# Wide attention loop of a decoder layer: maxima by halves in three PSUM banks, row sums among the small products, loads on ScalarE's queue, the inverse root on GpSimd, buffers of its own for the last chunk

## The chip, the cores and the metric

One Trainium2 chip, one core. Time is the device time of one execution in microseconds, the median of several runs; a profiled execution has a trace besides. Engines are named as in the profile: PE is TensorE, PEld its weight load, DVE VectorE, ACT ScalarE, POOL GpSimd, SP SyncE (which only issues transfers here).

## What is computed

A decoder layer on x of 4 x 1024 x 256 (float32): self-attention with three parts, layer norm, cross-attention with a bias by distance, layer norm, a mixture of eight experts, layer norm. The change is in the second and third part of the self-attention and the norm behind it. In the reference's words:

```python
causal_ctx = _mha(hidden, hidden, ca_Win, ca_bin, ca_Wout, ca_bout, 4)      # 4 heads of 64
ctx = ctx * (1.0 - 0.7) + causal_ctx * 0.7                                  # ctx: 16 narrow heads
meta_ctx = _mha(ctx, ctx, mc_Win, mc_bin, mc_Wout, mc_bout, 4)              # 4 heads of 64
ctx = ctx * (1.0 - META_W) + meta_ctx * META_W
x = layernorm(x + ctx @ Wo + bo)                                            # no gain, no offset
q = x @ Wq_cross + bq_cross                                                 # for the stage behind
# _mha: scores = q k / sqrt(64), softmax over 1024 keys, times v, times Wout, plus bout
```

## The kernel before

The program runs its stages one after the other. `wide_attentions` (L675 to L1478) is the third: both wide attentions in one loop, "joint" small products that mix the causal context and make the second attention's q, k and v, and "norm" small products that end in the layer norm and the cross-attention's query.

The loop has 16 groups of 16 steps, 256 in all. A group is a pair of heads (HP = 2) of one batch and one attention; groups 0 to 7 are the causal attention, 8 to 15 the second. In a step TensorE makes for each head of the pair 128 keys x 512 queries of scores in `pst` (two matmuls, L1169 and L1171; the second adds the negative row maximum through an extra row of `qs1`), ScalarE takes the exponential into the ring `probs` of four (L1315), VectorE adds head 0's and GpSimd head 1's exponentials into `sums` (L1062), and in odd steps TensorE multiplies two steps' exponentials by the values into `pacc` (L1150). The first eight steps of a group are the first half of the queries, a block; ScalarE copies `pacc` out, TensorE multiplies `sums` by ones into `pden` (`row_sums`, L1161), VectorE copies that into `evd` (L1349) in step 10 or 2, after that step's maxima and addition, and SyncE stores both (`store`).

The row maxima are made a group ahead: 16 units a group, each 128 queries x 1024 keys, two matmuls into the two banks of `pm` (L1135), then one reduction by VectorE (L1329). TensorE begins a unit when the preceding one is reduced (`mx_done`); the first eight units of all alternate between `pm` and `pg`. After eight units VectorE negates and transposes the maxima (`finish`), and SyncE takes them through DRAM into a row of `qs1` (`max_row`).

Small products run between steps by a written plan: `JOINT` and `NORM` name the step, counted from `begin(kind, c)`, in which TensorE makes each (`glue`). There are 8 chunks c of 512 tokens; joint chunk c runs in group c + 2, norm chunk c in group c + 10, the last one 8 steps (LAG) after the loop's end. All small products share the two banks of `pg` in turn: product u waits until u - 2 is taken (`pg_free`). VectorE answers a product in the step after (`answer`), at the head of that step and ahead of its maxima; ScalarE follows two steps after (`follow`). wide and narrow spread reciprocals of row sums over partitions; mix is the product with Wout; query and value are the second attention's; out is Wo with the residual and `bn_stats`; turn transposes the normed tokens. A product of float32 operands is three matmuls of their high and low parts (`mm3`, L48): cna and cnb, za and zb are these parts, cna and za by ScalarE (L1281, L1296), cnb by VectorE (L1451), zb by GpSimd (L1114). `deviations` (two steps after the last out) ends in 14 dependent operations of VectorE on 128x4, a Newton iteration for the inverse root; `normalise` (a step later) uses them. Query's two halves go to `ab`, a ring of two (ABR), which SyncE stores: ScalarE writes query q only when q - 2 has landed (`ab_out`).

SyncE works through one written order: per group the store of the second block before, then a wait for the products with the values, the seven loads of the groups ahead (two `load1`, four `load0`, one `loadv`, 512 KB each), stores and loads of the small products, `max_row` for each half, `store` of the first block, the stores of query, and `prepare`, which loads what the next chunk's wide needs. `prepare` for the last chunk waits, like the others, until its buffers `c64` and `a` are free.

## Time and profile before

| | us |
|---|---|
| median of 3 runs | 3330.87 (3330.83 to 3337.92) |
| the profiled execution | 3336.02 |
| its span, first to last instruction | 3334.3 |
| loop of the wide attentions, first to last exponential | 1107.5 to 2084.3 |

The span starts at the first instruction; all times of the views are counted from it. Engines overlap, so the busy shares of the page don't add up. A view of waits names for each instruction what ended its engine's idle time. PEclk is the granted clock as a share of 2.4 GHz, the mean of a stretch.

### The profile page before, as it was taken

The numbers are of one execution on the slowest core, as the hardware profiler recorded it, in microseconds if no ns is written. First come the engines' busy times: TensorE is split into PE (matmuls) and PEld (weight loads), VectorE is DVE, ScalarE is ACT, GpSimd is POOL, SyncE is SP. The second block draws the span as 40 slices with busy tenths as digits, with TensorE's granted clock in tenths as the row PEclk, the third lists the DMA queues.
The fourth block names the chain that finished last, engine by engine and source line by source line (L and its number), as shares of the span: only waits on it lengthen the run. The fifth ranks groups of instructions, "written<-read, shape, count | busy, mean of one in ns | idle before, by whom it ended". The sixth has DMA issues, their size and how long they took to land. (4 is left out here: it accounts for less than half of the span.)

```text
span 3334.3 us, 45606 instructions
## 1 busy us (share of the span) xinstructions
PE 2819.1 (85%) x14080; PEld 1809.9 (54%) x14081; DVE 2095.9 (63%) x2906; ACT 1395.2 (42%) x2432; POOL 965.4 (29%) x834
## 2 busy tenths in 40 slices
PE   7959999999998698988988889448888447699996
PEld 6734445545453345555544445346556336688885
DVE  5658877777773577776768887445555565233337
ACT  2306666666666243443433344114333212233335
POOL 4465620000000253343334444160000115433322
PEclk9969999999999799999999999769998678899998
DMA  6899973443520554454454442266565322313423
GB/s 229 304 230 289 272 178 54 66 67 52 75 42 27 129 120 134 120 148 140 124 142 119 112 113 73 86 131 88 86 88 77 95 90 87 137 63 130 166 95 127
DMA packets 243971, 409.04 MB, mean 123 GB/s; under 512 B 38687, under 2 KB 139143, under 8 KB 242503
## 3 DMA queue, kind: packets, MB, share of 16 engines
q1 hardware_dynamic: 215847, 323.35, 41.4%
q0 software_dynamic: 23712, 79.14, 7.0%
q10 hardware_dynamic: 4224, 4.19, 0.5%
q8 instruction: 101, 1.65, 0.2%
q14 instruction: 87, 0.71, 0.1%
HBM read 231.46 MB, written 175.12 MB: 122 GB/s over the span
## 5 line engine op out<-in xcount | busy, mean ns | idle before, releaser
L623 DVE TENSOR_REDUCE an_m<-an_psm 128x1 f32<-128x1024 f32 x512 | 604.4, 1220 | 186.6 <-PE an_psm L547 185.5
L603 ACT ACTIVATE an_probs<-an_pst 128x512 f32<-128x512 f32 x1024 | 533.1, 604 | 256.0 <-PE an_pst L574 255.7
L1315 ACT ACTIVATE wj_probs<-wj_pst 128x512 f32<-128x512 f32 x512 | 299.2, 597 | 459.6 <-PE wj_pst L1171 459.1
L1062 POOL TENSOR_TENSOR wj_sums<-wj_sums,wj_probs 128x512 f32<-128x512 f32 x192 | 285.4, 1486 | 422.7 <-ACT wj_probs L1315 422.3
L547 PE MATMUL an_psm<-an_ks,an_qs 127*128 127x512 f32 x1024 | 366.5, 442 | 39.5 <-DMA an_vs<-scr_v 30.8
L1329 DVE TENSOR_REDUCE wj_m<-wj_pm 128x1 f32<-128x1024 f32 x252 | 306.9, 1218 | 76.5 <-PE wj_pm L1135 74.3
L574 PE MATMUL an_pst<-an_qs,an_ks 128*128 128x512 f32 x1024 | 337.0, 407 | 10.1 <-issue 5.6
L547 PEld LDWEIGHTS an_psm<-an_ks,an_qs 127*128 127x128 f32 x1024 | 179.6, 198 | 274.2 <-issue 207.3
L559 PE MATMUL an_pacc<-an_probs,an_vs 128*32 128x512 f32 x2048 | 272.7, 604 | 11.3 <-ACT an_probs L603 11.0
L1150 PE MATMUL wj_pacc<-wj_probs,wj_vs 128*64 128x512 f32 x1024 | 261.6, 634 | 0.0
L574 PEld LDWEIGHTS an_pst<-an_qs,an_ks 128*128 128x128 f32 x1024 | 192.5, 189 | 121.0 <-ACT an_probs L603 69.4
L1135 PE MATMUL wj_pm<-wj_ks,wj_qs 128*128 128x512 f32 x504 | 178.7, 438 | 90.3 <-DVE wj_m L1329 73.2
L1169 PE MATMUL wj_pst<-wj_qs,wj_ks 128*128 128x512 f32 x512 | 216.5, 423 | 25.4 <-ACT wj_probs L1315 19.1
L1171 PE MATMUL wj_pst<-wj_qs,wj_ks 128*128 128x512 f32 x512 | 208.4, 407 | 0.0
L2339 DVE TENSOR_REDUCE ac_mneg<-ac_psm 128x4 f32<-128x616 f32 x128 | 102.6, 801 | 136.5 <-PE ac_psm L2249 136.5
L1062 DVE TENSOR_TENSOR wj_sums<-wj_sums,wj_probs 128x512 f32<-128x512 f32 x192 | 183.6, 956 | 3.6 <-ACT wj_probs L1315 3.3
L1079 POOL MEMSET wj_qs<- 64x2048 f32 x2 | 3.5, 1797 | 616.7 <-DMA scr_xs<-an_blank 616.7
L2891 DVE TENSOR_TENSOR ex_hid<-ex_gated,ex_pu 128x512 f32<-128x512 f32 x103 | 70.9, 688 | 165.8 <-PE ex_pu L48 165.1
L1135 PEld LDWEIGHTS wj_pm<-wj_ks,wj_qs 128*128 128x128 f32 x504 | 92.3, 200 | 149.2 <-DVE wj_m L1329 116.4
L2321 ACT ACTIVATE ac_probs<-ac_pst 128x1024 f32<-128x1024 f32 x64 | 65.5, 1024 | 240.9 <-PE ac_pst L2268 240.9
L1169 PEld LDWEIGHTS wj_pst<-wj_qs,wj_ks 128*128 128x128 f32 x512 | 100.2, 196 | 93.7 <-issue 43.0
L2268 PE MATMUL ac_pst<-ac_qs,ac_ks 128*128 128x512 f32 x256 | 102.7, 443 | 47.8 <-DMA ac_qs<-scr_xm 47.6
(376 smaller groups left out, 5448.5 us busy)
## 6 DMA issues: line engine op xcount, KB each, us to landing
ew_w<-scr_ws SPq DMA_DIRECT2D x10, 3072.0 KB, 13.9
scr_ws<-an_wpair POOLq DMA_DIRECT2D x27, 1024.0 KB, 6.1
an_qs<-scr_q SPq DMA_DIRECT2D x64, 256.0 KB, 11.7
an_ks<-scr_k SPq DMA_DIRECT2D x64, 256.0 KB, 13.1
ac_qs<-scr_xq SPq DMA_DIRECT2D x64, 256.0 KB, 7.7
wj_qs<-scr_cq SPq DMA_DIRECT2D x24, 512.0 KB, 8.8
wj_ks<-scr_ck SPq DMA_DIRECT2D x24, 512.0 KB, 10.6
wj_qs<-scr_mq SPq DMA_DIRECT2D x24, 512.0 KB, 9.1
```

The costliest lines, as they stand in the source:

```text
L547: last = pe.matmul(psm[:, n % 2, kh], qs[0:MROW, slot, j, q0:q0 + P], ks[0:MROW, slot, j, kh * CH:(kh + 1) * CH], start=True, stop=True)
L559: last = pe.matmul(pacc[j * AH:(j + 1) * AH], vs[:, slot, kc, j * AH:(j + 1) * AH], probs[:, s % 2, j], start=(kc == 0), stop=(kc == KC - 1))
L574: pe.matmul(pst[:, n % RING], ks[:, g, j, kc * P:(kc + 1) * P], qs[:, g, j, qh * CH:(qh + 1) * CH], start=True, stop=True).then_inc(st_rea ...
L603: act.activation(probs[:, s % 2, j], pst[:, (GH * s + j) % RING], ACT.Exp, scale=HD ** -0.5).then_inc(exp_done, 1)
L623: dve.tensor_reduce(m1[:, hq, col:col + 1], psm[:, n % 2], AX.XY, ALU.max).then_inc(mx_done, 1)
L1062: eng.tensor_tensor(sums[:, x % CPB, j], earlier, probs[:, s % RING, j], ALU.add).then_inc(sum_done[j], 1)
L1135: last = pe.matmul(dst[:, kh], qs0[:, slot, j, q0:q0 + P], ks0[:, slot, j, kh * CH:(kh + 1) * CH], start=True, stop=True)
L1150: last = pe.matmul(pacc[j * BHD:(j + 1) * BHD], vs[:, slot, kc, j * BHD:(j + 1) * BHD], probs[:, s % RING, j], start=(kc == 0), stop=(kc = ...
L1169: pe.matmul(pst[:, j], ks0[:, G % SLOT, j, kc * P:(kc + 1) * P], qs0[:, G % SLOT, j, qh * CH:(qh + 1) * CH], start=True, stop=False)
L1171: pe.matmul(pst[:, j], ks1[:, G % 2, j, kc * P:(kc + 1) * P], qs1[:, G % 2, j, qh * CH:(qh + 1) * CH], start=False, stop=True).then_inc(st ...
L1315: act.activation(probs[:, x % RING, j], pst[:, j], ACT.Exp, scale=BHD ** -0.5).then_inc(exp_done, 1)
L1329: dve.tensor_reduce(m1[:, hq, col:col + 1], src[:], AX.XY, ALU.max).then_inc(mx_done, 1)
```

## The change

- Maxima by halves. `pm` has three banks (MB). Each of a unit's two matmuls signals by itself and waits only until its bank is reduced; VectorE reduces 512 columns at a time into two columns of `m1` and combines them in `finish`. `pg` has no part in this any more.
- Row sums. `pden`, `row_sums` and VectorE's `copy_out` go; "sums" becomes a small product of kind "attend" in `pg`, in steps 1 and 9, first in its step's list, and VectorE answers it in the next step with the others.
- Order on VectorE in a step: answers, maxima, addition, then `deviations` (a step earlier than before), the low half cnb (a step after the answer), `normalise`.
- The plan: wide, narrow, mix, query and value of the joint chunks and wide of the norm chunks a step later, turn a step later; LAG 7. Lists keep the order in which chunks and kinds are gone through.
- Inverse root. `slopes` on GpSimd, 18 dependent operations, in the step after `deviations`, behind that step's addition; `normalise` waits for it (`rstd_done`).
- Loads. The seven loads of a group move from SyncE to ScalarE, from group 1 on: behind the exponentials of steps 2 and 4 (`load1`), 6 to 12 (`load0`), 14 (`loadv`). SyncE keeps those at the start.
- Tail. The last norm chunk has its own buffers (`final`), in parts of the loop's buffers that are free by then, so its loads and ScalarE's copies wait for the loop's end and not for the chunk before.

```diff
+        MB = 3
+        LAG = 7
...
-        pm = k.ps("pm", [P, 2, CH])
+        pm = k.ps("pm", [P, MB, CH])
         pg = k.ps("pg", [P, 2, CH])
-        pacc, pden = k.ps("pacc", [P, CH]), k.ps("pden", [P, CH])
+        pacc = k.ps("pacc", [P, CH])
...
-        JOINT = dict(wide=(1, 1), narrow=(2, 2), mix=(4, 5), query=(8, 9, 10, 11), value=(12, 13, 14, 15))
-        NORM = dict(wide=(1, 1), mix=(5, 6), out=(9, 10, 11, 12), turn=(15, 16), query=(19, 20))
+        JOINT = dict(wide=(2, 2), narrow=(3, 3), mix=(5, 6), query=(9, 10, 11, 12), value=(13, 14, 15, 16))
+        NORM = dict(wide=(2, 2), mix=(5, 6), out=(9, 10, 11, 12), turn=(16, 17), query=(19, 20))
...
-        for x in work:
-
-            work[x].sort(key=lambda u: (u[2] + (NCH if u[0] == "norm" else 0), u[1] != "wide", u[3]))
+        for x in range(BLOCKS):
+            work.setdefault(KC * (x + 1) + 1, []).insert(0, ("attend", "sums", x, 0))
...
+        usual = Buffers(c64[:], a[:], cna[:], cnb[:], za[:], zb[:], v64[:], x1[:], ab[:])
+        final = Buffers(spare_v[:, 0].rearrange("p (k n) -> p k n", k=KH), spare_v[:, 1].rearrange("p (k n) -> p k n", k=KH),
+                        *split(qs0[:, 2]), *split(ks0[:, 2]),
+                        spare_p[:, 0:NT * H].rearrange("p (t h) -> p t h", t=NT), spare_p[:, NT * H:2 * NT * H].rearrange("p (t h) -> p t h", t=NT),
+                        spare_p[:, 4 * CH:8 * CH].rearrange("p (r a n) -> p r a n", r=ABR, a=2))
+
+        def buffers(kind, c):
+
+            return final if (kind, c) == ("norm", NCH - 1) else usual
...
-                    if G + 1 < NGR:
-
-                        sp.wait_ge(pv_done, NSTEP * G)
-                        if G > 0:
-                            load1(G + 1)
-                    if G + 2 < NGR:
-                        load0(G + 2)
-                        loadv(G + 2)
...
-                if number(kind, c):
+                if u is final:
+                    sp.wait_ge(pv_done, STEPS)
+                elif number(kind, c):
...
+            def slopes(c):
+
+                pool.wait_ge(mv_done, NT * c + NT)
+                if c:
+                    pool.wait_ge(x1_done, NT * c)
+                link(pool.tensor_scalar(ve[:], mv[:, :, 1], EPS, None, ALU.add))
+                link(pool.tensor_scalar(rstd[:].bitcast(I32), ve[:].bitcast(I32), -0.5, float(0x5f3759df), ALU.mult, ALU.add))
+                for _ in range(4):
+                    link(pool.tensor_tensor(half[:], rstd[:], rstd[:], ALU.mult))
+                    link(pool.tensor_tensor(half[:], half[:], ve[:], ALU.mult))
+                    link(pool.tensor_scalar(half[:], half[:], -0.5, 1.5, ALU.mult, ALU.add))
+                    link(pool.tensor_tensor(rstd[:], rstd[:], half[:], ALU.mult))
+                pool.sem_inc(rstd_done, 1)
...
+                    part = 2 * (NM * G + n) + kh
+                    if part >= MB:
+
+                        pe.wait_ge(mx_done, part - MB + 1)
+                    pe.matmul(pm[:, part % MB], qs0[:, slot, j, q0:q0 + P], ks0[:, slot, j, kh * CH:(kh + 1) * CH],
+                              start=True, stop=True).then_inc(mx_ready, 1)
...
+                if what == "sums":
+                    for j in range(HP):
+                        pe.wait_ge(sum_done[j], (KC - 1) * (c + 1))
+                    for j in range(HP):
+                        last = pe.matmul(dst[j * ONES:(j + 1) * ONES], ones[:], sums[:, c % CPB, j], start=True, stop=True)
+                    last.then_inc(pg_ready, 1)
...
+                    G, s = divmod(x, NSTEP)
+                    if G and s == 2:
+
+                        act.wait_ge(pv_done, NSTEP * G)
+                    if G and s in (2, 4) and G + 1 < NGR:
+                        load1(act, G + 1, s // 2 - 1)
+                    if G and G + 2 < NGR:
+                        if s == 6:
+                            needs(act, G + 2)
+                        if s in (6, 8, 10, 12):
+                            load0(act, G + 2, s // 2 - 3)
+                        if s == 14:
+                            loadv(act, G + 2)
...
-                src = pg if N < HALF and n % 2 else pm
-                dve.tensor_reduce(m1[:, hq, col:col + 1], src[:], AX.XY, ALU.max).then_inc(mx_done, 1)
+                for kh in range(2):
+                    part = 2 * (NM * G + n) + kh
+                    dve.wait_ge(mx_ready, part + 1)
+                    dve.tensor_reduce(m1[:, hq, kh, col:col + 1], pm[:, part % MB], AX.X, ALU.max).then_inc(mx_done, 1)
                 if n % HALF == HALF - 1:
                     finish(G, hq)
 
             def finish(G, hq):
 
-                dve.wait_ge(mx_done, NM * G + (hq + 1) * HALF)
-                dve.tensor_scalar(mneg[:, 0:HP * NT], m1[:, hq], -1.0, None, ALU.mult).then_inc(m_chain, 1)
-                dve.wait_ge(m_chain, 2 * (CPB * G + hq) + 1)
+                dve.wait_ge(mx_done, 2 * (NM * G + (hq + 1) * HALF))
+                dve.tensor_tensor(m1[:, hq, 0], m1[:, hq, 0], m1[:, hq, 1], ALU.max).then_inc(m_chain, 1)
...
-                for kind, what, c, n in at(x - 2):
-                    if what == "out" and n == NT - 1:
-                        deviations(c)
-                for kind, what, c, n in at(x - 3):
-                    if what == "wide":
-                        i = number(kind, c)
-                        dve.wait_ge(cna_done, KH * i + n + 1)
-                        dve.tensor_tensor(cnb[:, n], c64[:, n], cna[:, n].bitcast(F32), ALU.subtract).then_inc(cnb_done, 1)
-                    if what == "out" and n == NT - 1:
-                        normalise(c)
                 if x < STEPS:
                     G, s = divmod(x, NSTEP)
                     for ahead, n in (divmod(n, NM) for n in units(G, s)):
                         maxima(G + ahead, n)
                     add_up(dve, 0, x)
-                    if x % KC == 2 and x > KC:
-                        copy_out(x // KC - 1)
-                elif x == STEPS:
-                    copy_out(BLOCKS - 1)
+                for kind, what, c, n in at(x - 1):
+                    if what == "out" and n == NT - 1:
+                        deviations(c)
+                for kind, what, c, n in at(x - 2):
+                    if what == "wide":
+                        i = number(kind, c)
+                        u = buffers(kind, c)
+                        dve.wait_ge(cna_done, KH * i + n + 1)
+                        dve.tensor_tensor(u.cnb[:, n], u.c64[:, n], u.cna[:, n].bitcast(F32), ALU.subtract).then_inc(cnb_done, 1)
+                for kind, what, c, n in at(x - 3):
+                    if what == "out" and n == NT - 1:
+                        normalise(c)
```

## Rows read from the trace of the kernel before

**Rows 1.** Page, first part: busy us, share of the span, instructions.
```profile
PE 2819.1 (85%) x14080; PEld 1809.9 (54%) x14081; DVE 2095.9 (63%) x2906; ACT 1395.2 (42%) x2432; POOL 965.4 (29%) x834
```

**Rows 2.** Windows view: length; PE, PEld, DVE, ACT, POOL busy (instructions); PEclk, DMA share, GB/s.
```profile
1107.50:1173.00 65.50, 53.51 (x174) 25.27 (x174) 43.78 (x53) 19.32 (x34) 25.64 (x28) 0.87 0.55 125
1173.00:1219.50 46.50, 43.18 (x170) 20.31 (x169) 35.33 (x45) 19.59 (x35) 29.09 (x20) 1.00 0.52 126
1219.50:1723.30 503.80, 455.08 (x1857) 261.11 (x1856) 366.35 (x456) 203.40 (x352) 186.57 (x128) 0.96 0.51 135
1282.20:1344.70 62.50, 56.26 (x233) 32.23 (x232) 45.74 (x59) 25.39 (x45) 23.38 (x16) 0.97 0.51 137
1723.30:1793.00 69.70, 54.00 (x211) 29.03 (x210) 48.38 (x79) 23.49 (x41) 33.16 (x31) 0.90 0.42 105
1793.00:2042.00 249.00, 218.08 (x905) 121.10 (x904) 210.13 (x324) 100.96 (x177) 104.66 (x68) 0.95 0.42 109
1854.10:1915.30 61.20, 53.47 (x228) 29.70 (x228) 52.31 (x81) 25.30 (x46) 26.22 (x17) 0.97 0.47 123
2084.30:2165.20 80.90, 41.22 (x154) 27.93 (x150) 37.82 (x100) 15.25 (x25) 10.98 (x7) 0.73 0.26 89
```

**Rows 3.** Waits of PE: us, times, longest; groups 3 (three rows), 12, 10.
```profile
PE wj_pm L1135 <- DVE wj_m L1329: 2.4, 4, 0.9
PE wj_pst L1169 <- ACT wj_probs L1315: 2.3, 1, 2.3
PE wj_pg L48 <- POOL wj_zb L1114: 0.9, 1, 0.9
PE wj_pm L1135 <- DVE wj_m L1329: 7.7, 5, 4.0
PE wj_pm L1135 <- DVE wj_m L1329: 8.5, 5, 4.2
```

**Rows 4.** Timeline, group 3: start, us, what [idle before, ended by].
```profile
1310.36 1.35 SPq L865 DMA_DIRECT2D scr_cm<-wj_mrows  x4
...
1322.97 0.67 DVE L1349 COPY wj_evd<-wj_pden 64x512 f32<-64x512 f32 x1
...
1324.66 0.98 SPq L938 DMA_DIRECT2D scr_mq<-wj_ab  x2
...
1327.77 0.69 ACT L1268 ACTIVATE wj_ab<-wj_pg,wj_bias 128x512 fp32r<-128x512 f32 x1 [6.64 <-DMA scr_mq<-wj_ab]
```

**Rows 5.** Lines view by shape, whole span: reductions of VectorE (busy, mean ns).
```profile
L1329 DVE TENSOR_REDUCE wj_m<-wj_pm 128x1 f32<-128x1024 f32 x252 | 306.9, 1218 | 76.5 <-PE wj_pm L1135 74.3 <-DVE wj_rstd L1413 0.3
...
L2339 DVE TENSOR_REDUCE ac_mneg<-ac_psm 128x4 f32<-128x616 f32 x128 | 102.6, 801 | 136.5 <-PE ac_psm L2249 136.5
```

**Rows 6.** Lines L1413, L1062, L1089 one by one: ns min/median/max, first and last start.
```profile
L1413 DVE SCALAR_TENSOR_TENSOR wj_rstd<-wj_half,wj_rstd x32: 161/164/1216, 1782.7 to 2151.1; 128x4 f32<-128x4 f32 x32
...
L1062 POOL TENSOR_TENSOR wj_sums<-wj_sums,wj_probs x192: 1260/1296/2108, 1118.1 to 2084.4; 128x512 f32<-128x512 f32 x192
L1062 DVE TENSOR_TENSOR wj_sums<-wj_sums,wj_probs x192: 670/684/1835, 1120.7 to 2088.4; 128x512 f32<-128x512 f32 x192
...
L1089 POOL TENSOR_SCALAR wj_bo<-wj_boraw x1: 235/235/235, 1156.8 to 1156.8; 128x2 f32<-128x2 f32 x1
```

**Rows 7.** Waits of VectorE: group 3, then group 12.
```profile
DVE wj_ab L1372 <- ACT wj_ab L1268: 8.6, 3, 4.9
...
DVE wj_m L1329 <- PE wj_pm L1135: 1.3, 3, 0.8
```

**Rows 8.** DMA issues: KB each, us to landing; then one line of ScalarE.
```profile
wj_ks<-scr_mk SPq DMA_DIRECT2D x24, 512.0 KB, 11.2
...
in_xt<-in_x_dram ACTq DMA_DIRECT2D x8, 512.0 KB, 4.9
...
L266 ACTq DMA_DIRECT2D in_xt<-in_x_dram x8: 384/384/523, 1.9 to 139.0; - x8
```

**Rows 9.** Timeline, tail.
```profile
2107.16 0.18 DVE L1428 TENSOR_TENSOR wj_recip<-wj_rden,wj_recip 128x16 f32<-128x16 f32 x1
...
2110.93 1.10 SPq L909 DMA_DIRECT2D scr_rwide<-wj_recip  x2
...
2136.58 2.37 POOL L1117 TENSOR_TENSOR wj_v<-wj_v,wj_obias 128x1024 f32<-128x1024 f32 x1
```

More of the change, by code:

```diff
@@ L1 @@
+from collections import namedtuple
 from contextlib import ExitStack
@@ new lines, in needs, with load0 @@
+        def needs(eng, G):
+            if G >= NKIND:
+                c = CPB * (G % NKIND // NP) + CPB
+                for r in range(ABR):
+                    eng.wait_ge(ab_out[r], 16 * 4 * c // ABR)
+                eng.wait_ge(mv_out, 16 * c)
+        def load0(eng, G, n):
+            m, g = source(G)
+            dst, name, r, part = ((qs0, "q", 0, 0), (ks0, "k", 0, 0), (qs0, "q", 1, 0), (ks0, "k", 1, 1))[n]
+            eng.dma_start(dst[r * BHD:(r + 1) * BHD, G % SLOT].bitcast(F32),
+                          scr[m + name][part, g * P:(g + 1) * P].rearrange("(j d) n -> d j n", j=HP)).then_inc(loaded0[G % SLOT], 16)
@@ L923, in load_residual @@
             def load_residual(c):
-                if c:
+                u = buffers("norm", c)
+                if u is final:
+                    sp.wait_ge(pv_done, STEPS)
+                elif c:
                     sp.wait_ge(pg_free, past("norm", "out", c - 1, NT - 1))
@@ L1076, in split_weights, with link @@
                 pool.tensor_tensor(w[:, 1, kh, part], src[:, kh, part], w[:, 0, kh, part].bitcast(F32), ALU.subtract).then_inc(w_lo, 1)
+            links = [0]
+            def link(instruction):
+                instruction.then_inc(chain, 1)
+                links[0] += 1
+                pool.wait_ge(chain, links[0])
+            def slopes(c):
[10 more added lines that the diff above has]
+                pool.sem_inc(rstd_done, 1)
             for slot in range(2):
@@ L1152, in values @@
                     last.then_inc(pv_done, 1)
-            def row_sums(x):
-                for j in range(HP):
-                    pe.wait_ge(sum_done[j], (KC - 1) * (x + 1))
-                if x:
-                    pe.wait_ge(den_out, x)
-                for j in range(HP):
-                    last = pe.matmul(pden[j * ONES:(j + 1) * ONES], ones[:], sums[:, x % CPB, j], start=True, stop=True)
-                last.then_inc(den_ready, 1)
             def scores(G, s, j):
@@ L1195, in glue @@
                 i = number(kind, c)
+                b = buffers(kind, c)
                 if u >= 2:
                     pe.wait_ge(pg_free, u - 1)
-                if what == "wide":
+                if what == "sums":
[4 more added lines that the diff above has]
+                    last.then_inc(pg_ready, 1)
+                elif what == "wide":
                     pe.wait_ge(sel_done, 2)
@@ L1354, in answer @@
                 i = number(kind, c)
+                b = buffers(kind, c)
                 src = pg[:, u % 2]
                 dve.wait_ge(pg_ready, u + 1)
-                if what == "wide":
-                    dve.wait_ge(c_in, 16 * i + 16)
-                    dve.tensor_tensor(c64[:, n], c64[:, n], src, ALU.mult).then_inc(pg_free, 1)
+                if what == "sums":
+                    if c >= CPB:
+                        dve.wait_ge(ev_out[c % CPB], 48 * (c // CPB))
+                    dve.tensor_copy(evd[:, c % CPB], src[0:HP * ONES]).then_inc(pg_free, 1)
+                elif what == "wide":
+                    dve.wait_ge(*((c_last, 16) if b is final else (c_in, 16 * i + 16)))
+                    dve.tensor_tensor(b.c64[:, n], b.c64[:, n], src, ALU.mult).then_inc(pg_free, 1)
                 elif what == "narrow":
@@ L1392, in answer @@
                     dve.tensor_tensor(xb[:, n], src, xa[:, n].bitcast(F32), ALU.subtract).then_inc(pg_free, 1)
-            links = [0]
-            def link(instruction):
-                instruction.then_inc(chain, 1)
-                links[0] += 1
-                dve.wait_ge(chain, links[0])
             def deviations(c):
                 dve.wait_ge(stats_done, NT * c + NT)
+                if c:
+                    dve.wait_ge(x1_done, NT * c)
                 for n in range(NT):
                     dve.bn_aggr(mv[:, n], stats[:, n]).then_inc(mv_done, 1)
-                dve.wait_ge(mv_done, NT * c + NT)
-                link(dve.tensor_scalar(ve[:], mv[:, :, 1], EPS, None, ALU.add))
-                link(dve.tensor_scalar(rstd[:].bitcast(I32), ve[:].bitcast(I32), -0.5, float(0x5f3759df), ALU.mult, ALU.add))
-                for _ in range(4):
-                    link(dve.tensor_tensor(half[:], rstd[:], rstd[:], ALU.mult))
-                    link(dve.scalar_tensor_tensor(out=half[:], in0=half[:], scalar=-0.5, in1=ve[:], op0=ALU.mult, op1=ALU.mult))
-                    link(dve.scalar_tensor_tensor(out=rstd[:], in0=half[:], scalar=1.5, in1=rstd[:], op0=ALU.add, op1=ALU.mult))
             def normalise(c):
+                dve.wait_ge(rstd_done, c + 1)
+                x1 = buffers("norm", c).x1
                 for n in range(NT):
```

173 lines of the change are left out of this document (81 added, 92 removed).

## The prediction, made before the changed kernel was seen

> **What bounds the kernel now.** The first part of the page [rows 1] gives averages over the whole span. The change touches one stage, so I went from there to the windows view, cut at the groups of the wide loop [rows 2]: a group is 16 steps, and the bounds are the starts of every 32nd exponential (L1315). Group 0 lasts 65.5 us; group 1, without small products, 46.5. Groups 2 to 9, with the joint small products, last 503.8/8 = 62.98 on average, and group 3 (1282.20:1344.70) stands for them. Group 10 lasts 69.7. Groups 11 to 14, with the norm products, last 249.0/4 = 62.25, and group 12 (1854.10:1915.30) stands for them. From the last exponential to the last store it is 80.9 us.
>
> TensorE fills the loop, but not to the brim: it is busy 56.26 of 62.5 us in group 3 and 53.47 of 61.2 in group 12. The waits view of the same windows says for what it waits [rows 3]: in group 3 2.4 us for VectorE's maxima, 2.3 for an exponential, 0.9 for a half of a split operand; in group 12 7.7 for maxima alone; in group 10 8.5 for maxima. In groups 0 and 1 its idle time is 12.0 and 3.3 us [rows 2], and there it has no other partner. The granted clock is 0.97 in groups 3 and 12, 1.00 in group 1, 0.87 in group 0: some stretches ran at 1.2 GHz in place of 2.4, and 3% of a group is 1.9 us. Without waits and at the full clock TensorE would need 62.5 - 6.2 - 1.9 = 54.4 us for group 3 and 61.2 - 7.7 - 1.8 = 51.7 for group 12. VectorE is busy 45.74 and 52.31 us there [rows 2]: in the norm groups it is already the fuller engine.
>
> The 2.3 us has its cause far off, which the timeline shows [rows 4]. ScalarE stands idle for 6.64 us until 1327.77, before query 2, whose buffer must first be stored from query 0. SyncE issues that store only at 1324.66, behind the store of the row sums, and VectorE copies those (L1349) only at 1322.97, behind the maximum and the addition of step 10.
>
> **The change part by part.**
>
> Maxima in halves. One reduction of 1024 columns takes 1218 ns, one of 616 takes 801 [rows 5]: 417 ns for 408 columns, 1.02 each. A half of 512 is then 801 - 104 x 1.02 = 695 ns, an estimate, and two are 1390: +0.17 us per unit. Sixteen units add 2.75 us of VectorE to a group, the combining operation on 8 columns, twice, 0.33 at the 164 ns of a small operation [rows 6]: 3.1. In return TensorE need not wait for the whole of the preceding unit: with three banks it writes a unit's first half while the preceding one's second half is still being reduced.
>
> Row sums in the ring of small products. Matmuls and copy stay and fall into the same steps (1 and 9), but VectorE copies at the head of step 10 with the other answers, no longer behind the maximum (1.22 us) and the addition (0.68 to 1.84 [rows 6]). Query also moves a step later. From query 0's product to query 2's lie two steps, 2 x 62.98/16 = 7.9 us. Query 0's two halves (about 1.5), the store of the sums (0.9) and the store with its landing (1324.66 to 1327.77, 3.1 [rows 4]) come to 5.5. So I strike ScalarE's wait, and with it TensorE's 2.3 us. If SyncE is not free by then, the wait is back: rival C.
>
> Wide, mix and narrow move a step later, and the second half of the split behind the addition. That puts a step between an operand and its product and takes away the 0.9 us and its like. What is late next is VectorE's own queue.
>
> Joint groups. VectorE: 45.74 + 3.1 = 48.8 busy; of its idle 16.8, 8.6 (waits for ScalarE's query [rows 7]) and some 2.4 at maxima go, and 5.8 stay: 54.6. TensorE needs 54.4. Two engines so equally full still wait for each other; I leave the 2.4 us that TensorE waits for maxima today and take 56.9. Bounds: 54.4, and 60.3 if these waits grow with the longer halves. Eight groups: 8 x (62.98 - 56.9) = 48.6.
>
> Inverse root on GpSimd. VectorE loses 14 links per chunk, of 164 ns and up to 1216 [rows 6]: about 3.3 us with one stretched. GpSimd gets 18; a small operation on 128x2 took it 235 ns [rows 6], and with the wait between links I take 0.3 each: 5.4 us. Bounds: 18 x 0.2 = 3.6, and 18 x 1.2 = 21.6 if every link is stretched like VectorE's worst. Behind the chain on GpSimd is queued its addition of step 15, wanted two steps later by the row sums; there is time. On VectorE the four normalisations now wait for the chain, and TensorE's turn product for them. GpSimd can start after its addition of step 14 (1.3 to 2.1 us [rows 6]); VectorE reaches the normalisations after maximum, finish and addition of step 15, some 5 us later. The chain costs it 0 to 2 us; I add 0.9.
>
> What stretches these links shows in the additions: one and the same shape takes VectorE 670 to 1835 ns and GpSimd 1260 to 2108 [rows 6]. The Trainium skill, SBUF — State Buffer, section "Who interferes with whom", has the rule: a VectorE operation with two inputs in SBUF contends with a GpSimd operation that reads SBUF, because its second input comes through the interface that they share, while a reduction never contends. By that rule a link can be held up by an addition but not by maxima, which are most of VectorE's time: it speaks for the lower part of my bounds, and for rival E only where additions crowd.
>
> Norm groups. VectorE: 52.31 - 3.3 + 3.1 = 52.1 busy. It is idle 8.9 now; 1.3 of that at maxima [rows 7] and 0.5 between links go. At most 7.1 stay (59.2, with the chain 60.1), at least some 2 if TensorE runs ahead and products are ready when VectorE comes. I take 6.0 + 0.9: 59.0. Four groups: 4 x (62.25 - 59.0) = 13.0. Bounds 54.4 and 62.
>
> Group 0: less the 12.0 idle, plus 24 units x 0.17 = 4.1, less some 2 of clock: gain 9.9 (4 to 16). The eight units ahead of it run at VectorE's pace: -1.4. Group 1: 3.3. Group 10: 8.5 less a kept 2.5, 6.0; the rest of its idle time is where it meets the norm weights, which come no earlier. Group 15 has no maxima: 0.
>
> Loads on ScalarE's queue. Seven issues per group leave SyncE and stand behind exponentials of even steps. A ScalarE issue of 512 KB took 0.38 us [rows 8], and the engine is busy 25.4 of 62.5 [rows 2]: 0. The last load of scores' operands is issued in step 12 and wanted in step 16, some 10 us later. On ScalarE's queue, one at a time, a load landed in 4.9 us, in SyncE's burst in 11.2 [rows 8]. I take the first, 0, with 1 us per group as the other end.
>
> Tail. The last chunk's reciprocals are ready at 2107.34 and stored only from 2110.93, because SyncE stands before loads into buffers still in use; its residual sum ends at 2138.95 [rows 9]. With buffers of its own the first gains 3.5 us. The second then ends at some 2134, though the preceding chunk's chain now stands before it on GpSimd: 4.9. The last chunk's own chain is 2.6 longer. That leaves 2.3 at least, up to 9 if the earlier copy of the sums carries through: I take 6.
>
> **Sum.** 48.6 + 13.0 + 9.9 - 1.4 + 3.3 + 6.0 + 0 + 6 = 85.4. The profiled execution took 3336.02 us (span 3334.3), 5.15 above the median of the runs, 3330.87. 3336.0 - 85.4 = 3250.6, against the median 3245.
>
> **Rivals.** B, VectorE becomes the bound: the halves' 3.1 us eat what the third bank gives. Joint groups lose the 2.3 us and the clock's 1.9, little else (60.3); norm groups nothing; group 0 4, group 10 2, tail 6, start -1.4: 8 x 2.7 + 10.6 = 32, 3299. For it: 52.1 us busy in norm groups. Against: group 1, where VectorE is busy 35 of 46.5 and TensorE still waits 3.3, which is latency and not load.
> C, query 0's store stays late: joint groups keep 2.3 + 1.9, 8 x 4.2 = 34 less gain, 3279. For it: the exchange of the maxima row, which starts at 1310.36 [rows 4], holds SyncE for some 8 us just before. Against: 2.4 us of margin.
> D, third bank and early copy suffice fully: joint and norm groups at 54.4, tail, groups 0 and 10 at their better ends: 20 + 18 + 9 = 47 more, 3198.
> E, slower: each link on GpSimd waits out a VectorE operation, 1.2 us in place of 0.3. VectorE then stands before the normalisations and TensorE before the turn, 15 us more in each of 8 chunks: +120, 3365. It outweighs the gain from a chain of 17 us on (85.4/8 = 10.7 above the 6.4 that is covered). For it: links of 1216. Against: the median link on VectorE is 164 [rows 6].
>
> **How the numbers follow.** Chances: forecast 0.54, B 0.13, C 0.15, D 0.10, E 0.08. The forecast's own bounds (joint groups 2 us each way, norm groups 2.5, group 0 6, tail 4, not all on one side) are 3220 to 3270. The range is to hold it, C, most of B and part of D: 3205 to 3297. A measurement of this kernel tells about 0.2%, 7 us, from no change. Forecast, C, D and B are faster, less 0.03 for a B with a half stretched chain, which is the same: 0.89; E is slower: 0.08.
>
> **What would show it.** Right: groups 2 to 9 at 55 to 59 us with no wait of ScalarE for the query's store, halves of 0.69 us, under 3 us of TensorE's waits for maxima in a joint group, norm groups at 57 to 61, a chain of 4 to 7 us, a tail of 72 to 79. Wrong: halves above 0.8 us, a wait for loaded operands at the head of a group, a chain above 15 us, norm groups above 62.

## The result, and the profile after

| | median us | lowest to highest | runs |
|---|---|---|---|
| before | 3333.80 | 3329.66 to 3341.11 | 8 |
| after | 3253.19 | 3244.48 to 3264.17 | 8 |

The ratio is 0.9757, 95% interval 0.9741 to 0.9773: 80.6 us, against a forecast of 85.4. The profiled execution took 3256.35 us, its span 3254.6. The page's first part, answering to [rows 1]:

```profile
PE 2787.9 (86%) x14080; PEld 1809.6 (56%) x14081; DVE 2088.6 (64%) x3082; ACT 1402.0 (43%) x2432; POOL 996.2 (31%) x978
```

VectorE and ScalarE are as busy as before; TensorE, for the same 14080 instructions, 31 us less. The windows view, cut at the same places of the loop as [rows 2] (groups 0, 1, 2 to 9, 3, 10, 11 to 14, 12, then 15, which the rows of before left out, and the tail), columns as there:

```profile
1110.11:1168.77 58.66, 48.47 (x174) 25.29 (x174) 45.94 (x77) 19.32 (x33) 22.63 (x26) 0.87 0.61 139
1168.77:1214.09 45.32, 43.21 (x169) 20.65 (x168) 37.54 (x62) 20.20 (x35) 28.60 (x22) 0.96 0.47 119
1214.09:1648.58 434.49, 426.12 (x1851) 252.03 (x1850) 368.43 (x603) 207.37 (x352) 188.26 (x128) 1.00 0.57 158
1268.99:1323.18 54.19, 53.26 (x233) 31.62 (x232) 45.99 (x76) 25.93 (x44) 23.52 (x16) 1.00 0.60 158
1648.58:1711.02 62.44, 52.08 (x213) 29.18 (x212) 46.55 (x76) 23.55 (x41) 33.47 (x36) 0.89 0.44 115
1711.02:1950.07 239.05, 212.69 (x905) 122.88 (x904) 201.03 (x341) 102.43 (x176) 120.34 (x141) 0.96 0.41 114
1771.35:1830.58 59.23, 52.64 (x227) 30.61 (x226) 50.25 (x86) 25.66 (x45) 30.12 (x36) 0.97 0.46 126
1950.07:2003.96 53.89, 44.84 (x188) 23.77 (x188) 29.18 (x48) 24.09 (x44) 26.73 (x30) 0.94 0.22 70
2003.96:2083.10 79.14, 41.57 (x154) 28.79 (x150) 34.42 (x66) 15.32 (x26) 22.06 (x61) 0.73 0.27 91
```

| stretch | before | forecast | after |
|---|---|---|---|
| first maxima to first exponential | 17.6 | 19.0 | 16.9 |
| group 0 | 65.5 | 55.6 | 58.7 |
| group 1 | 46.5 | 43.2 | 45.3 |
| groups 2 to 9 | 503.8 | 455.2 | 434.5 |
| group 10 | 69.7 | 63.7 | 62.4 |
| groups 11 to 14 | 249.0 | 236.0 | 239.1 |
| group 15 | 42.3 | 42.3 | 53.9 |
| tail | 80.9 | 74.9 | 79.1 |

These differences sum to 85.4 us, by chance the forecast to the digit; the rest of the two profiled executions is 5.7 us longer, in code that the change leaves alone. The table shows that two large errors cancel: the joint groups gave 69.3 us where I had 48.6, and groups 10 to 15, taken together, 5.6 (361.0 to 355.4) where I had 19.0. That the whole came within 5 us of the forecast is luck.

Where the time went is read from TensorE's waits (us, times, longest). Of before, groups 2 to 9, then 11 to 15 (1793.02:2084.30):

```profile
PE wj_pst L1169 <- ACT wj_probs L1315: 18.4, 8, 2.4
PE wj_pm L1135 <- DVE wj_m L1329: 17.6, 32, 0.9
PE wj_pg L48 <- POOL wj_zb L1114: 7.1, 8, 0.9
PE wj_pg L48 <- DVE wj_cnb L1451: 5.6, 8, 0.7
...
PE wj_pm L1135 <- DVE wj_m L1329: 30.9, 20, 4.0
```

Of after, the same groups (1214.09:1648.58, then 1711.02:2003.96):

```profile
PE wj_pg L49 <- DVE wj_cnb L1502: 4.8, 8, 0.6
PE wj_pm L1183 <- DVE wj_m L1383: 3.0, 9, 0.3
...
PE wj_pg L1271 <- DVE wj_x L1462: 28.1, 5, 6.0
PE wj_pm L1183 <- DVE wj_m L1383: 1.4, 4, 0.3
```

In the joint groups 48.7 us of waits became some 8, and TensorE's busy time fell from 455.1 to 426.1 us: 40 and 29 us make the 69.3. The mean granted clock rose from 0.96 to 1.00, which stands for some 20 of the 29 (0.04 of 503.8 us, an estimate). Of the other 9, some 4, an estimate as well, belong to the waits themselves: a product right behind a wait took 0.50 us where others took 0.40 (those for the maxima in before, at the full clock), and 56 waits became 18. Some 2 are six records that the view of after lacks (1851 for 1857), and the rest stays open. A joint group now lasts 54.3 us, close to the 54.4 that I had worked out as TensorE's own need, with 1.0 us of waits still in it. In groups 11 to 15 30.9 us of waits for maxima became 28.1 of waits for the turn product (L1271): the wait changed its name and nothing else. Group 12's start shows it (timeline: start, us, what, [idle before, ended by]):

```profile
1768.08 1.66 POOL L1087 TENSOR_TENSOR wj_sums<-wj_sums,wj_probs 128x512 f32<-128x512 f32 x1 [2.20 <-ACT wj_probs L1356]
...
1769.82 0.24 POOL L1116 TENSOR_SCALAR wj_ve<-wj_mv 128x4 f32<-128x4 f32 x1
...
1775.00 0.20 POOL L1122 TENSOR_TENSOR wj_rstd<-wj_rstd,wj_half 128x4 f32<-128x4 f32 x1
1775.29 2.33 DVE L1462 TENSOR_SCALAR wj_x<-wj_x,wj_mv,wj_rstd 128x256 f32<-128x256 f32 x4 [2.65 <-POOLq L1123]
1775.44 1.38 POOL L1087 TENSOR_TENSOR wj_sums<-wj_sums,wj_probs 128x512 f32<-128x512 f32 x1 [0.24 <-POOL wj_rstd L1122]
...
1777.76 1.09 PE L1271 MATMUL wj_pg<-all_ident,wj_x 128*128 128x128 f32 x4 [5.52 <-DVE wj_x L1462]
```

GpSimd begins the chain (L1116 to L1122) behind its addition of step 14, at 1769.82, and ends it at 1775.20: 5.4 us, as forecast. VectorE has stood 2.65 us for it and needs 2.33 for four normalisations (L1462), 1.36 of them for one that runs beside GpSimd's addition of step 15, which the chain has also put off; TensorE, which nothing holds up ahead of that any more, has stood 5.52.

### The profile page after: what moved, and what is told of

Its sections match the earlier page's. It is cut to its first block and busy times, and to the rows that moved or that the text cites. A ratio compares the mean times of both kernels' runs of the same rounds, so it can differ in the third digit from the quotient of the medians.

```text
span 3254.6 us, 45964 instructions
## 1 busy us (share of the span) xinstructions
PE 2787.9 (86%) x14080; PEld 1809.6 (56%) x14081; DVE 2088.6 (64%) x3082; ACT 1402.0 (43%) x2432; POOL 996.2 (31%) x978
## 5 line engine op out<-in xcount | busy, mean ns | idle before, releaser
L1087 POOL TENSOR_TENSOR wj_sums<-wj_sums,wj_probs 128x512 f32<-128x512 f32 x192 | 276.1, 1438 | 347.9 <-ACT wj_probs L1356 345.2
L1383 DVE TENSOR_REDUCE wj_m<-wj_pm 128x1 f32<-128x512 f32 x512 | 325.5, 681 | 31.1 <-PE wj_pm L1183 30.9
L1197 PE MATMUL wj_pacc<-wj_probs,wj_vs 128*64 128x512 f32 x1024 | 255.0, 620 | 0.0
L1087 DVE TENSOR_TENSOR wj_sums<-wj_sums,wj_probs 128x512 f32<-128x512 f32 x192 | 170.4, 888 | 8.4 <-ACT wj_probs L1356 8.1
L2364 ACT ACTIVATE ac_probs<-ac_pst 128x1024 f32<-128x1024 f32 x64 | 65.5, 1024 | 244.7 <-PE ac_pst L2311 244.7
L2715 POOL DMA_INDIRECT scr_ys<-ex_yrow,ex_xrow x71 | 69.4, 978 | 230.5 <-ACT ex_yrow L2873 219.9
## 6 DMA issues: line engine op xcount, KB each, us to landing
an_ks<-scr_k SPq DMA_DIRECT2D x64, 256.0 KB, 13.3
```

The costliest lines, as they stand in the source:

```text
L1087: eng.tensor_tensor(sums[:, x % CPB, j], earlier, probs[:, s % RING, j], ALU.add).then_inc(sum_done[j], 1)
L1197: last = pe.matmul(pacc[j * BHD:(j + 1) * BHD], vs[:, slot, kc, j * BHD:(j + 1) * BHD], probs[:, s % RING, j], start=(kc == 0), stop=(kc = ...
L1383: dve.tensor_reduce(m1[:, hq, kh, col:col + 1], pm[:, part % MB], AX.X, ALU.max).then_inc(mx_done, 1)
```

## The experiments

### What carried the joint groups

Whole units again: 1024 columns in two banks, all else as changed.

```diff
-                for kh in range(2):
-                    part = 2 * (NM * G + n) + kh
-                    dve.wait_ge(mx_ready, part + 1)
-                    dve.tensor_reduce(m1[:, hq, kh, col:col + 1], pm[:, part % MB], AX.X, ALU.max).then_inc(mx_done, 1)
+                N = NM * G + n
+                dve.wait_ge(mx_ready, N + 1)
+                dve.tensor_reduce(m1[:, hq, 0, col:col + 1], pm[:, 0:2], AX.XY, ALU.max).then_inc(mx_done, 1)
```

> Maxima of 1024 columns in two banks as before the change, a unit begun when the one before it is reduced; all else as changed. Theory (halves and the third bank carry the joint groups to TensorE's floor of 54.3 us): TensorE's waits for maxima are back, 2.5 to 5 us per joint group (57 to 59), 3 to 6 in groups 0, 10 and 11 to 14: 3290 to 3315 us. Rival (the order on VectorE carries it; whole units take 3.1 us less of VectorE per group): joint groups at 54 to 56, norm groups at 57 to 59, 3240 to 3265 us.

Halves in two banks:

```diff
-        MB = 3
+        MB = 2
```

> Halves of 512 columns stay, with two banks in place of three. Theory (halving is what lets TensorE run ahead): joint groups stay within 1 us of 54.3, total 3253 to 3268 us. Rival (the third bank is what does it): a half's product waits for the reduction two halves before; joint groups at 57 to 59 like whole units, 3285 to 3315 us.

Measured: 3288.27 us (ratio to before 0.9861, 0.9839 to 0.9882) and 3264.47 (0.9799, 0.978 to 0.9817). TensorE's waits in groups 2 to 9, whole units first (1227:1684.2, 457 us), then two banks (1214.2:1659.2, 445 us):

```profile
PE wj_pm L1182 <- DVE wj_m L1382: 20.1, 17, 2.2
```

```profile
PE wj_pm L1183 <- DVE wj_m L1383: 7.2, 9, 1.7
```

20.1 us, 7.2, and 3.0 with three banks; a joint group lasts 57.15, 55.6 and 54.3 us. So 43 of the 81 us come without any halves, and both theories hold in part: halving gives 24 us of the whole time, the third bank 11. The 43 are a lower bound: this run also lacks the alternation between `pm` and `pg` that before had in the first eight units, and its stretch from the first maxima to the first exponential takes 26.6 us, for 17.6 in before, 19.7 with two banks of halves and 16.9 in after. Of the 24 us, 7 are thus won at the start. The whole units measured at 57.15 what I had forecast with the halves (56.9).

VectorE's answers of steps 2 and 10 behind the maxima and the addition:

```diff
+                late = x < STEPS and any(u[1] == "sums" for u in at(x - 1))
+                if not late:
-                for kind, what, c, n in at(x - 1):
-                    answer(kind, what, c, n)
+                    for kind, what, c, n in at(x - 1):
+                        answer(kind, what, c, n)
...
                     add_up(dve, 0, x)
+                if late:
+                    for kind, what, c, n in at(x - 1):
+                        answer(kind, what, c, n)
```

> In steps 2 and 10 of a group VectorE takes the row sums and the other products of the step only behind the maxima and the addition. Theory (the early copy of the sums frees SyncE for query's store in time): ScalarE waits for that store again, TensorE 2 to 3 us per joint group; joint groups at 56 to 58, total 3266 to 3285 us. Rival (query's later step and the freed SyncE queue suffice): joint groups at 54 to 55, 3250 to 3260 us.

The loads back on SyncE:

```diff
                         norm_weights()
+                    if G + 1 < NGR:
+                        sp.wait_ge(pv_done, NSTEP * G)
+                        load_second(G + 1)
+                    if G + 2 < NGR:
+                        needs(sp, G + 2)
+                        load_first(G + 2)
+                        loadv(sp, G + 2)
...
-                    if G and s in (2, 4) and G + 1 < NGR:
-                        load1(act, G + 1, s // 2 - 1)
...
```

> The seven loads of a group go back to SyncE, at the place in its order that they had before the change. Theory (they were hidden before too, and are now): within 4 us of the changed kernel, 3249 to 3258 us. Rival (SyncE's issues and their landing hold up the stores of the sums and of query behind them): ScalarE waits for the store of query, joint groups 1.5 to 3 us longer: 3265 to 3280 us.

Measured: 3314.31 us (0.9957, 0.9941 to 0.9973) and 3257.54 (0.9766, 0.9735 to 0.9798). The first costs 61 us, far over either theory, and not by its mechanism: ScalarE waits for no store. TensorE waits for the bank itself (groups 2 to 9):

```profile
PE wj_pg L49 <- DVE wj_evd L1410: 15.0, 8, 1.9
PE wj_pg L1243 <- DVE wj_evd L1410: 12.1, 8, 1.6
```

Once the sums lie in the ring of two, their copy (L1410) holds up the product after next, 1.9 and 1.5 us a group. The early answer is thus not a gain on top of the ring; it is what the ring costs nothing by. The second is 4 us above the changed kernel, inside the scatter. In its profiled execution two stretches differ more and nearly cancel: the joint groups take 443.2 us for 434.5, with 13.3 us of TensorE's waits for the low half cnb for 4.8, and group 10 takes 56.8 for 62.4. So in the whole time the loads were hidden before and are now, nearly; whether their place costs a joint group 1 us, one execution doesn't show. In before ScalarE waited for query's store in all eight joint groups:

```profile
ACT wj_ab L1268 <- DMA scr_mq<-wj_ab: 53.3, 8, 6.7
```

It doesn't in after, nor in either of these two. Which of the three edits freed it (the early copy, SyncE without the loads, query's later step) is open; with either of the first two undone the others suffice, and query at its old step was not tried. Nor was the plan's other step, that of wide, mix and narrow, taken back by itself.

### What took the norm groups' gain

The inverse root on VectorE again, 14 links behind the aggregation, all else as changed:

```diff
+                dve.wait_ge(mv_done, NT * c + NT)
+                link(dve.tensor_scalar(ve[:], mv[:, :, 1], EPS, None, ALU.add))
+                link(dve.tensor_scalar(rstd[:].bitcast(I32), ve[:].bitcast(I32), -0.5, float(0x5f3759df), ALU.mult, ALU.add))
+                for _ in range(4):
+                    link(dve.tensor_tensor(half[:], rstd[:], rstd[:], ALU.mult))
...
-                dve.wait_ge(rstd_done, c + 1)
```

> The inverse root goes back to VectorE, 14 links straight behind the aggregation; all else stays as changed. Theory (the turn is late because the chain on GpSimd starts only behind the addition of step 14 and takes 5.4 us): TensorE's wait of 5.5 to 6.0 us for the turn product goes, so groups 11 to 15 lose 4 to 6.5 us each and the tail 3 to 8, together 23 to 40: 3213 to 3230 us. Rival (VectorE is the bound of the norm groups): its 3.3 us more per chunk eat that, groups 11 to 14 stay at 59 to 61: 3247 to 3262 us.

The turn later:

```diff
-        LAG = 7
+        LAG = 8
-        NORM = dict(wide=(2, 2), mix=(5, 6), out=(9, 10, 11, 12), turn=(16, 17), query=(19, 20))
+        NORM = dict(wide=(2, 2), mix=(5, 6), out=(9, 10, 11, 12), turn=(17, 18), query=(20, 21))
```

> The inverse root stays on GpSimd; the turn product moves from steps 16 and 17 to 17 and 18, query to 20 and 21, LAG 8. Theory (a question of place alone): a step is some 3.5 us, so of the 5.5 to 6.0 us of TensorE's wait 0 to 2.5 stay; groups 11 to 15 lose 3 to 6 us each, the tail gains 0 to 3: 3225 to 3243 us. Rival (what stands behind the chain moves with it, or VectorE is the bound): groups 11 to 14 stay at 59 to 60, 3250 to 3258 us.

The normalisations later as well:

```diff
-                for kind, what, c, n in at(x - 3):
+                for kind, what, c, n in at(x - 4):
                     if what == "out" and n == NT - 1:
                         normalise(c)
```

> The inverse root stays on GpSimd; VectorE's four normalisations move a step later too, behind the maxima and the addition of step 16, with the turn product in steps 17 and 18, query in 20 and 21, LAG 8. Theory (VectorE itself stands 2.65 us for the chain, and the maxima queued behind it hold TensorE up): the chain ends before VectorE comes to the normalisations, TensorE's 5.3 us for maxima go; groups 11 to 14 at 53 to 57 us, group 15 at 44 to 47: 3215 to 3232 us. Rival (VectorE is simply too full there): groups 11 to 14 stay at 59 to 63: 3245 to 3260 us.

Measured: 3228.31 us (0.9695, 0.9679 to 0.9711), 3256.48 (0.9768, 0.9743 to 0.9793) and 3231.40 (0.9696, 0.967 to 0.9722). TensorE's waits in groups 11 to 15 of each; the chain on VectorE first (277.5 us in all):

```profile
PE wj_pm L1159 <- DVE wj_m L1359: 16.6, 8, 3.2
PE wj_pg L1247 <- DVE wj_x L1452: 1.9, 1, 1.9
```

the turn later (305.6 us):

```profile
PE wj_pm L1183 <- DVE wj_m L1383: 27.2, 8, 5.3
PE wj_pg L1243 <- DVE wj_zb L1448: 11.0, 5, 2.5
```

the normalisations later too (283.0 us):

```profile
PE wj_pg L1243 <- DVE wj_zb L1448: 8.5, 5, 1.9
PE wj_pm L1183 <- DVE wj_m L1383: 7.2, 8, 3.8
```

The changed kernel has 292.9 us there. Moving the turn alone does nothing for the total: VectorE stands at the same place of its program for the chain, and what waits behind it is now maxima in place of the turn, 27.2 us for 28.1. Moving the normalisations a step later frees it in part: VectorE's waits for the chain fall from 13.2 us to 8.4, and TensorE's for maxima and turn from 29.5 to 11.9. By the medians that is 22 us less; in the profiled executions groups 11 to 15 are 10 us shorter, 7 of them in group 15. The chain on VectorE, which doesn't wait for GpSimd's addition, does as much: by the medians 25 us less, and in the profiled executions groups 11 to 15 are 15 us shorter and the tail 8. So the 14 small operations, which VectorE does in 3.8 us, cost less on the fuller engine than 5.4 us on an idle one. The theories of the first and third run hold in the time; their sizes by group were too hopeful. With the chain on VectorE groups 11 to 15 lose 3.1 us each, not 4 to 6.5. In the third run groups 11 to 14 still last 59.0 us on average, where the theory had 53 to 57 and the rival 59 to 63: the wide product now meets the turn's answer in the ring (8.5 us), and the row sums wait for GpSimd's additions, which stand behind the chain (5.3 us).

### Group 0

GpSimd's biases and splits at step 16 in place of 8, VectorE's reciprocals of the narrow sums at 16 to 19:

```diff
-                if x == NSTEP // 2:
+                if x == NSTEP:
                     pool.wait_ge(small_in, 16 * 7)
...
-                if NSTEP - 4 <= x < NSTEP:
+                if NSTEP <= x < NSTEP + 4:
...
-                if x == NSTEP:
+                if x == 2 * NSTEP:
                     act.wait_ge(bo_done, 3)
```

> GpSimd's biases and split of the joint weights start at step 16 in place of 8, VectorE's reciprocals of the narrow sums at steps 16 to 19 in place of 12 to 15. Theory (in group 0 both engines stand for transfers that land near 1155 us, and TensorE 8.3 us for the additions behind): group 0 falls from 58.7 to 48 to 52 us, group 1 grows by 0 to 3: 3243 to 3250 us. Rival (the work holds up group 1 as much): 3251 to 3256 us.

Measured: 3241.39 us (0.9721, 0.9694 to 0.9748), 12 less than the changed kernel, and a little more than the theory gave. The waits of group 0, of TensorE and GpSimd in before, then of both in after, where VectorE also stands 5.5 us for its transfer (L1514):

```profile
PE wj_pm L1135 <- DVE wj_m L1329: 12.0, 17, 1.8
...
POOL wj_bo L1089 <- DMA wj_obias<-in_L_attn_bo_dram: 15.2, 1, 15.2
...
PE wj_pst L1206 <- ACT wj_probs L1356: 8.3, 1, 8.3
...
POOL wj_bo L1136 <- DMA wj_obias<-in_L_attn_bo_dram: 20.0, 1, 20.0
```

Groups 0 and 1 of this run:

```profile
1103.69:1150.79 47.10, 45.23 (x173) 23.57 (x173) 43.54 (x75) 19.33 (x33) 19.12 (x15) 0.97 0.76 168
1150.79:1197.80 47.01, 43.92 (x170) 20.65 (x169) 40.92 (x64) 20.15 (x34) 33.58 (x33) 0.96 0.48 127
```

In after GpSimd stood 20.0 us for the small vectors (L1136), its additions behind that, ScalarE 8.9 us for room in its ring, and TensorE 8.3 us. In before GpSimd stood 15.2 us for the same vectors, ScalarE 0.6, and TensorE not at all: there the maxima were the later ones. Put off, group 0 takes 47.1 us for 58.7, and group 1 47.0 for 45.3.

### The tail, and versions that combine

The last chunk in the common buffers, LAG 8:

```diff
-            return final if (kind, c) == ("norm", NCH - 1) else usual
+            return usual
```

> The last norm chunk in the common buffers as before the change, LAG 8; all else as changed. Theory (its own buffers start the last chunk's loads and reciprocals 3.5 us earlier, but three waits for chains stand behind): the stretch from the last exponential to the next stage grows by 2 to 5 us from 87.6, 3254 to 3259 us. Rival (the buffers carry the tail, the chains hide): it grows by 8 to 15 us, 3261 to 3270 us.

Measured: 3259.25 us (0.979, 0.9764 to 0.9816). From the last exponential to the next stage's first product it takes 93.2 us for 87.6: its own buffers, together with the step of LAG, are worth 5.6, a little over the first theory. In after the last chunk's reciprocals are stored at once, against the 3.6 us between in [rows 9]; the rest goes into the chain of the chunk before it (tail, after):

```profile
2027.84 0.18 DVE L1473 TENSOR_TENSOR wj_recip<-wj_rden,wj_recip 128x16 f32<-128x16 f32 x1
2028.05 1.07 SPq L939 DMA_DIRECT2D scr_rwide<-wj_recip  x2
...
2042.70 0.22 POOL L1116 TENSOR_SCALAR wj_ve<-wj_mv 128x4 f32<-128x4 f32 x1 [8.53 <-DVE wj_mv L1456]
...
2047.75 5.44 DVE L1462 TENSOR_SCALAR wj_x<-wj_x,wj_mv,wj_rstd 128x256 f32<-128x256 f32 x4 [4.06 <-POOLq L1123]
2047.84 2.53 POOL L1164 TENSOR_TENSOR wj_ks<-wj_vs,wj_ks 128x512 fp32r<-128x512 f32 x2 [0.18 <-POOL wj_rstd L1122]
2050.33 2.38 POOL L1167 TENSOR_TENSOR wj_probs<-wj_probs,wj_obias 128x1024 f32<-128x1024 f32 x1
...
2053.33 1.09 PE L1271 MATMUL wj_pg<-all_ident,wj_x 128*128 128x128 f32 x4 [10.37 <-DVE wj_x L1462]
```

TensorE stands 10.37 us: 5.0 for the chain (2042.70 to 2047.75), and 5.44 for four normalisations that the last chunk, alone, does in 1.38.

Three versions with the weights later and the chain on VectorE. In one piece, as above:

> The inverse root back on VectorE in one piece, and the small weights later: two edits that gave 25 and 12 us each alone. Theory (two separate places): the sum, 3212 to 3220 us. Rival (the gain of one is eaten in the other's place): above 3224 us.

In three parts, normalisations in step 16, turn and query a step later; then in two parts with the changed kernel's steps:

```diff
+                        slopes(c, True, 1)
+                for kind, what, c, n in at(x - 2):
+                    if what == "out" and n == NT - 1:
+                        slopes(c, False, 2)
+                for kind, what, c, n in at(x - 3):
+                    if what == "out" and n == NT - 1:
+                        slopes(c, False, 1)
```

> Small weights later as in the run of that name; the inverse root on VectorE in three parts, behind the additions of steps 13 (6 links), 14 (6) and 15 (3, with the last round); normalisations in step 16, turn in steps 17 and 18, query in 20 and 21, LAG 8. Theory (in the norm groups TensorE is held up by one clump of small work on VectorE, wherever it stands, and by no lack of time): the 4.7 us for maxima that chain on VectorE in one piece left go as well, groups 11 to 14 at 53 to 56, group 15 at 43 to 47: 3196 to 3212 us. Rival (VectorE full): groups 11 to 14 stay at 57.5, 3214 to 3222 us.

> The inverse root on VectorE in two parts, 8 links in step 13 and 6 in step 14, normalisations in step 15, turn and query in the steps of the changed kernel; small weights later. Theory (with the chain in one piece its 3.8 us stand before two steps' maxima, 3.2 us of TensorE's wait each time; two pieces fit between maxima): of 16.6 us of waits for maxima in groups 11 to 15 some 8 go, with a few us of clock: 3208 to 3216 us. Rival (the same work only stands later, now ahead of the normalisations and the turn): 3218 to 3226 us.

Measured: 3222.04 us (0.9672, 0.9654 to 0.969), 3219.00 (0.9669, 0.9636 to 0.9703) and 3233.18 (0.9703, 0.9686 to 0.972). Groups 11 to 15 of the second, then of the third:

```profile
PE wj_pm L1159 <- DVE wj_m L1359: 16.6, 16, 1.8
PE wj_pg L1219 <- DVE wj_zb L1424: 11.0, 5, 2.5
```

```profile
PE wj_pm L1159 <- DVE wj_m L1359: 13.1, 11, 2.1
PE wj_pg L1247 <- DVE wj_x L1456: 12.0, 5, 2.6
```

The first two beat both kernels and can't be told apart. Spreading brought nothing: in three parts the maxima wait the same 16.6 us in smaller pieces and the wide product 11.0; in two, 13.1 and, with the chain's end now ahead of the normalisations, 12.0 for the turn. The 11.0 us also stand in the run with the turn alone later, so they go with the turn's step and not with the spreading. The rival (VectorE full between the last out and the turn) is the better reading there, argued from this and not shown. One piece and the weights together give 31 us where each alone gave 25 and 12. The missing 6 are likely scatter in the joint groups: there its profiled execution takes 441.4 us, with 11.0 of waits for maxima, for 433.8 and 434.7 (3.0 and 4.2) of the two alone, and the run with common buffers in the tail, whose edit doesn't touch these groups, has 8.8 of such waits.

## Why the prediction was right or wrong

**What bounds the kernel.** Right: TensorE, held up by waits and by the clock, with a floor of 54.4 us in a joint group; 54.3 was reached, with 1.0 us of waits in it, so the floor was put 1 us too high. The sign "groups 2 to 9 at 55 to 59 us" was missed on the good side.

**Maxima in halves.** The half was sized at 695 ns and took 681. Two in a row overlap in the record and take 1.28 us, not 1.39 (the second line, just ahead of group 12):

```profile
L1383 DVE TENSOR_REDUCE wj_m<-wj_pm 128x1 f32<-128x512 f32 x512 | 325.5, 681 | 31.1 <-PE wj_pm L1183 30.9
...
1769.89 1.28 DVE L1383 TENSOR_REDUCE wj_m<-wj_pm 128x1 f32<-128x512 f32 x2
```

So the 3.1 us that VectorE was to grow by are not there either: in group 3 it is busy 45.99 us for 45.74. What failed is "I leave the 2.4 us that TensorE waits for maxima today": 0.3 to 0.4 us a group are left. The run with whole units shows that halves and the third bank take away just what I left standing, with the clock that hung on it: 57.15 to 54.3 us, eight times, 23 us, against the 20.7 by which the joint groups beat the forecast. Rival D's 54.4 was right for these groups. The room between VectorE's 46.0 us (48.8 in the forecast) and the group's 54 was enough; I had argued from "two engines so equally full" where three banks let one run ahead of the other.

**Row sums, order.** ScalarE's wait for query's store is gone, as forecast; rival C fell. The reason given, the early copy, isn't shown: with the copy late again the wait stays away too. Of the split operands' waits, which the plan's later steps were to take away, the one for zb is gone (7.1 us in eight groups), the one for cnb is not (5.6 to 4.8). That the ring itself would make the copy's place critical I had not seen.

**Inverse root, norm groups.** The chain's length was right (5.4 us), its cover was not. "The chain costs it 0 to 2 us; I add 0.9" counted VectorE's wait (2.65) and took it for TensorE's. The path is longer: GpSimd's addition of step 14, chain, four normalisations, turn, and TensorE, no longer held up by maxima ahead of it (4.0 us at once in before's group 12, [rows 3]), comes to it earlier than before. It pays 5.5 to 6.0 us per chunk, at the head of the next group. So the first chunk's stall left group 10, and the last came to group 15, which I had put at 0 and which grew by 11.6: 6.0 of this wait, 3.2 of busy time at a lower clock (44.84 for 41.63 us), the rest waits for exponentials and a split operand. Shown by the chain on VectorE (25 us less) and by the normalisations moved a step later (22 less). Rival E had the mechanism, a chain that VectorE and then TensorE stand for, but tied it to links of 1.2 us; links of 0.2 with 0.08 between were enough.

**Group 0.** Gain 6.8 for 9.9. The reading of its 12.0 us was right, all of it waits for maxima, and 1.9 of such waits are left. What failed is the step from there to a gain of 12.0: GpSimd's wait for the small weights, 15.2 us in before and covered there, now reaches TensorE with 8.3 us. The run with the weights later takes these away.

**Loads.** Forecast 0, at most 1 us a group; measured 4 us in all, inside the scatter, though the profiled executions differ by 1.1 us a joint group.

**Tail.** 1.8 for 6. The buffers' part was about right (4.9 forecast, 5.6 with the step of LAG); the chains on GpSimd took it back, over the 2.6 that I had put for one: with the chain on VectorE the tail to the next stage is 79.4 us for 87.6.

## What to carry to other kernels

When work moves from a full engine to an idle one, follow the path and not the load: the new engine's queue ahead of it, the hand-over back, and who stands behind the waiting instruction, since a consumer that was held up by something else arrives earlier once that is cured. Sum a forecast over neighbouring stretches too, as a stall that crosses a boundary looks like a gain in one and a loss in the next. And when a forecast leaves a wait standing, size it by the buffers between the two engines, not by how full they are.

## What the runs showed of the hardware

The normalisation is an operation of VectorE with one tensor in SBUF and two columns of scalars. Its line in after one by one (ns min/median/max, first and last start):

```profile
L1462 DVE TENSOR_SCALAR wj_x<-wj_x,wj_mv,wj_rstd x28: 399/412/2423, 1715.0 to 2052.8; 128x256 f32<-128x256 f32 x28
```

In the tail of after each of the first three (1.51, 1.35 and 2.42 us) ended about 0.15 us after one of GpSimd's operations (of 1.26, 1.31 and 2.38 us; two halves L1164, one L1167). The Trainium skill, SBUF — State Buffer, section "Who interferes with whom", has for this that a tensor_scalar can enter a mode in which it takes both of VectorE's port pairs, one of them shared with GpSimd, and that whoever issues first holds that pair for the whole instruction. The trace agrees for the second and third, which start 0.11 us after GpSimd's operation; the first starts, by its record, 0.09 us ahead of GpSimd's and is the longer one all the same. The half of that section that I weighed, on operations with two inputs, spoke for short links, and they were: most of the 144 on GpSimd took 192 to 200 ns. Six took 486 to 595; each of these ran beside one of VectorE's additions and ended 0.05 to 0.06 us after it.

The clock took more than I had seen in it. TensorE stood from some 1772.2 to 1777.76 in group 12 of after; the windows view of what followed (PEclk is the figure behind POOL's; the microsecond left out is at 0.50 too):

```profile
1776.00:1777.00 1.00, 0.00 (x0) 0.00 (x0) 1.00 (x2) 0.00 (x0) 0.81 (x1) 1.00 0.00 0
1777.00:1778.00 1.00, 0.24 (x1) 0.27 (x2) 1.00 (x3) 0.00 (x0) 0.00 (x0) 0.58 0.00 0
1778.00:1779.00 1.00, 1.00 (x5) 0.98 (x5) 0.81 (x2) 0.11 (x1) 0.00 (x0) 0.50 0.41 138
...
1780.00:1781.00 1.00, 1.00 (x4) 0.56 (x2) 1.00 (x3) 0.34 (x1) 0.00 (x0) 0.72 0.17 44
```

The grant is 1.00 well into the stall, falls to 0.50, 1.2 GHz, shortly before TensorE sets in again, and is back after some 2.8 us of work. So this stall costs some 1.4 us more behind it (an estimate, half of the 2.8), and of the 69.3 us that the joint groups gained some 20 came back as clock, without a wait of its own in any view.
